# A decoder layer on one core: ACT scales the first output tiles between its two last small operations instead of behind them

### What does this kernel compute?

```python
def _L0_ffn_ref(x, A, B, Wr):            # LORA_R = 16, TOP_K = 2, SCALE = 4
    flat = x.reshape(-1, orig_shape[-1])
    logits = flat @ Wr.T
    topk_vals, topk_idx = jax.lax.top_k(logits, TOP_K)
    ...
    gates = jax.nn.softmax(sparse, axis=-1)
    mid = jnp.einsum('tf,erf->ter', flat, A)
    all_deltas = jnp.einsum('ter,eor->teo', mid, B) * SCALE
    delta = jnp.sum(gates[:, :, None] * all_deltas, axis=1)
    return delta.reshape(*orig_shape[:-1], -1)
...
x = x + _L0_ffn_ref(_layernorm(x, axis=-1), L0_ffn_A, L0_ffn_B, L0_ffn_Wr)
```

### What does the change do?

On ACT, the four scalings (`ffn_scale`, the body of the old loop) stand no longer behind all else. Scaling 0 comes between the first copy of the gates and the second exponential, scalings 1 and 2 between that exponential and the second copy, and scaling 3 behind it. The waits and operands of each instruction are the same; no other engine's program changes.

```diff
             ffn_copy_xT(6, 7)
-            ffn_gT_hi(0)
-            ffn_exp(1)
-            ffn_gT_hi(1)
-            for n in range(UTILES):
+            def ffn_scale(n):
                 act.wait_ge(f_y, n + 1)
                 act.wait_ge(f_scale, 1)
                 act.activation(y_scaled[:, n, :], FFN_Y[n][:, :], ACT.Copy, scale=g_scale[:, n:n + 1]).then_inc(f_scaled, 1)
+
+            ffn_gT_hi(0)
+            ffn_scale(0)
+            ffn_exp(1)
+            ffn_scale(1)
+            ffn_scale(2)
+            ffn_gT_hi(1)
+            ffn_scale(3)
```

### What did one profiled run look like?

The page is one execution under the profiler, slowest core; times in us unless marked ns, Lnnn a source line. Parts: engine busy times, 40 slices in busy tenths (PEclk is TensorE's granted clock), DMA queues, the critical chain, the costliest instruction groups (busy, mean ns, idle before and its releaser), DMA issues.

```text
span 600.0 us, 9386 instructions
## 1 busy us (share of the span) xinstructions
PE 567.5 (95%) x2978; PEld 470.2 (78%) x2978; DVE 483.9 (81%) x843; ACT 299.5 (50%) x611; POOL 253.1 (42%) x207
## 2 busy tenths in 40 slices
PE   6989999999959999999999999999999999999793
PEld 5977888887747888888788888888888888888682
DVE  5888777858688879797887979879797887979954
ACT  4453243344476456645735754563674565465512
POOL 0353514115347338515634841652483176144113
PEclk9999999999978999999999999999999999999998
DMA  8951515074702090164219017232811912340003
GB/s 301 338 165 48 159 37 175 28 202 79 202 1 106 2 209 36 70 107 102 105 24 185 35 70 130 80 105 48 161 54 51 155 55 105 70 70 0 2 1 140
DMA packets 65803, 60.17 MB, mean 100 GB/s; under 512 B 6836, under 2 KB 52148, under 8 KB 65784
## 3 DMA queue, kind: packets, MB, share of 16 engines
q1 hardware_dynamic: 65784, 59.93, 38.8%
HBM read 45.76 MB, written 10.49 MB: 94 GB/s over the span
## 4 chain that ended last, share of the span: by engine, by line
PE 62%; DVE 17%; issue 11%; ACT 4%; POOL 4%; DMA 0%; POOLq 0%; DVEq 0%; SPq 0%; ACTq 0%
PE bank L462 18%; PE bank L463 17%; PE bank L464 17%; PE bank L649 4%; PE bank L666 3%; DVE xacc L1047 2%; ACT rope_tmp L787 2%; DVE mid_lo L1047 2%; PE bank L468 1%; DVE rope_tmp L1047 1%; PE bank L732 1%; DVE q_mem L1047 1%; DVE pT_second L1047 1%; DVE turned L1047 1%; DVE bank L1047 1%
## 5 line engine op out<-in xcount | busy, mean ns | idle before, releaser
L787 ACT ACTIVATE rope_tmp<-bank 64x512 f32<-64x512 f32 x160 | 95.0, 594 | 126.1 <-PE bank L464 95.5
L1610 POOL TENSOR_TENSOR rope_tmp<-rope_tmp,sinT 128x512 f32<-128x512 f32 x64 | 82.1, 1291 | 115.8 <-ACT rope_tmp L787 115.8
L462 PE MATMUL bank<-wide_hi,mid_hi 128*128 128x512 f32 x320 | 125.1, 391 | 2.1 <-DVE rope_tmp L1047 1.6
L463 PE MATMUL bank<-wide_lo,mid_hi 128*128 128x512 f32 x320 | 124.6, 389 | 0.0
L464 PE MATMUL bank<-wide_hi,mid_lo 128*128 128x512 f32 x320 | 124.5, 389 | 0.0
L462 PE MATMUL bank<-xnT_hi,wide_hi 128*128 128x512 f32 x256 | 102.2, 399 | 0.3 <-POOL wide_lo L1550 0.3
L463 PE MATMUL bank<-xnT_lo,wide_hi 128*128 128x512 f32 x256 | 100.1, 391 | 0.0
L464 PE MATMUL bank<-xnT_hi,wide_lo 128*128 128x512 f32 x256 | 99.7, 390 | 0.0
L1550 POOL TENSOR_TENSOR wide_lo<-raw,wide_hi 128x512 fp32r<-128x512 f32 x64 | 85.2, 1365 | 33.4 <-ACT wide_hi L787 33.4
L1047 DVE TENSOR_TENSOR rope_tmp<-bank,cosT 128x512 f32<-128x512 f32 x80 | 55.1, 688 | 49.6 <-ACT rope_tmp L787 49.3
L462 PEld LDWEIGHTS bank<-wide_hi,mid_hi 128*128 128x128 f32 x320 | 60.1, 188 | 15.6 <-DVE rope_tmp L1047 2.2
(11 more groups left out here) (137 smaller groups left out, 946.3 us busy)
## 6 DMA issues: line engine op xcount, KB each, us to landing
late<-v_scratch SPq DMA_DIRECT2D x64, 256.0 KB, 6.4
raw<-in_L_xattn_Wq SPq DMA_DIRECT2D x8, 1024.0 KB, 9.4
raw<-in_L_xattn_Wo SPq DMA_DIRECT2D x8, 1024.0 KB, 5.0
v_scratch<-turned SPq DMA_DIRECT2D x16, 256.0 KB, 2.6
v_scratch<-pT_second SPq DMA_DIRECT2D x16, 256.0 KB, 3.0
k_rot<-k_rot SPq DMA_DIRECT2D x7, 512.0 KB, 3.0
raw<-in_ctx SPq DMA_DIRECT2D x8, 256.0 KB, 4.0
q_mem<-in_L_xattn_Wv SPq DMA_DIRECT2D x4, 512.0 KB, 5.9
```

The costliest lines, as they stand in the source:

```text
L462: pe.matmul(dst, lhs[0], rhs[0], start=first, stop=False)
L463: pe.matmul(dst, lhs[0], rhs[1], start=False, stop=False)
L787: return act.activation(dst, src, ACT.Copy)
L1610: pool.tensor_tensor(swapped[:, b, :], swapped[:, b, :], sinT[:, t * UTOK:(t + 1) * UTOK], ALU.mult).then_inc(rope_sin, 1)
```

### What were the times without the change?

| what | value |
|---|---|
| time, median of 3 runs | 604.24 us (604.13 to 604.31) |
| the profiled execution: time, span | 601.8 us, 600.0 us |
| busy: PE, DVE, ACT, POOL | 567.5, 483.9, 299.5, 253.1 us |
| second copy of the gates on ACT (`ffn_gT_hi(1)`) starts | 588.59 us |
| DMA in 596 to 597 us | 385 GB/s |

### Faster or slower?

Run time stayed within half a per cent, down by 0.38%.

The changed kernel takes 601.47 us (median of 22 runs, 598.94 to 604.01) against 604.15 us for the kernel before (22 runs beside them): a ratio of 0.9962 with a 95% interval of 0.9947 to 0.9977. That is 2.7 us less by the medians, and 1.4 to 3.2 us less by the interval.

What follows compares the result with a forecast made beforehand. The prediction took the tail as bounded by ACT's scalings, POOL's adds and SP's in-order stores over the first four tiles. With the last stores about 2.8 us earlier, it subtracted 2.7 from 604.24: 601.5 us, range 600.9 to 602.4.

Steps and rivals of the forecast that it cites:

- The chain and its sum: First four tiles: scalings on ACT, adds on POOL, stores in tile order; POOL starts near 587.0, adds end near 592.0.
- scalings 1 and 2 fit in ahead of the gates' second copy: On ACT, these two scalings fit between the second exponential's end near 587.1 and the gates' copy at 588.59.
- The step that failed: DVE's small gate operations beside POOL's adds: no stretch expected, since DVE's tile results ran beside the adds at 0.68 us each.
- a cost of at most 0.1 us, for the later exponential: Second exponential waits for one scaling of about 0.6 us, ends near 587.1; DVE wants it at 587.24.
- some 0.6 us of slack: DVE's results, finished at 593.25, could be some 0.6 us later before setting the last store, near 593.9.
- the prediction's shift: Tile 3's store and the last store both move about 2.8 us earlier, the last from 596.67 to near 593.9.
- The strongest way to a slower kernel: DVE's small gate operations, stretched over 3.4 us by POOL's adds, give about 605 us; chance of slower by over 0.2%: 0.02.

Runs made afterwards that it cites:

- the one run in which DVE started 0.02 us ahead: The changed kernel with the second exponential put ahead of the first scaling on ACT; 601.87 us, ratio 0.9955 to the kernel before.

### Why was the prediction right, and where its path was not?

Instants in this section count from the start of the second group's logits on DVE, which the change does not touch; from there to the end the old kernel took 14.24 us (the tail).

**The main cause.** The kernel became 2.7 us faster because POOL gets its first tile 2.78 us earlier (1.29 instead of 4.07 us) and then never waits: its last add ends at 6.29 instead of 9.04 us, and the last store goes out at 8.46 instead of 10.91 (in a second profile of the changed kernel, in which TensorE's clock did not fall). Before, the finished tiles 4 to 7 stood behind tile 3 in the queue of stores. Storing the tiles of the old kernel about in the order in which they come ready, with nothing moved on ACT, gave 601.79 us, 0.9963 of the old kernel, and a tail of 12.62 us. So the queue behind tile 3 was a real cost, 1.62 us of the tail; then the stores themselves, at 377 to 387 GB/s without a pause over the last five full us, set the end. Getting the tiles finished earlier does more: the tail of the changed kernel is 11.78 us in its first profile and 11.55 in the second.

**The chain and its sum.** The prediction took the chain of scalings, adds and stores from the old trace and expected the last add near 592.0 in the time of that trace, 6.24 us into this stretch. It came at 6.29 in one execution and 6.31 in another. The 2.7 us of gain predicted are the 2.68 us of the medians; the interval of the ratio allows 1.4 to 3.2 us, so a match this close is in part luck.

**All three scalings were needed.** The prediction let scalings 1 and 2 fit in ahead of the gates' second copy. With scaling 0 alone moved, POOL did one add and then waited 2.45 us, and the kernel took 603.87 us, a ratio of 1.0002 to before.

**The step that failed: nothing for DVE's small operations beside POOL.** The prediction gave DVE a cost of at most 0.1 us, for the later exponential, and that part was right: the operation that makes the chosen gates starts at 1.49 us instead of 1.48. But it also said that POOL's adds would not stretch DVE's small operations, because DVE's big tile results ran beside the adds at 0.68 us each. In the changed kernel the operation that makes the chosen gates, 128x16 elements and 0.18 us long before, takes 1.11 us. The exponential is not the reason: with it just as late, but POOL held until that operation was done, it took 0.18 us. POOL's add is the reason: one unused add put into the old kernel stretched the same operation to 1.03 us, until the add ended. A memset at that place, which only writes SBUF, left it at 0.17 us. And with one of its inputs moved to PSUM it took 0.17 us beside the same add.

The Trainium skill, "SBUF — State Buffer", section "Who interferes with whom", says that a DVE instruction with two inputs in SBUF contends with a GpSimd instruction that reads SBUF, and not with one that only writes it. These runs agree on both: 1.03 us beside an add, 0.17 us beside a memset. The evidence used in the prediction was of the wrong kind: DVE's tile results read one tensor from PSUM and one from SBUF.

**Why the sum held all the same.** The stretch delays DVE's tile 7 by 0.94 us in the second profile (8.43 instead of 7.49 us). The prediction gave it some 0.6 us of slack before it would set the last store, so it overran: the last store went out at 8.46 us where the prediction's shift puts it at 8.14. Most of the 0.3 us came back at the end: the span ended 3.09 us after the last store instead of 3.33, with the last stores 0.6 to 0.7 us apart instead of 0.5. That wider spacing left less to move behind the last one is the likely reason, not a tested one. Here the sum was lucky: it counted neither the overrun nor what made up for it. Without the collision but with the old order of stores the end was no earlier to speak of: 11.47 us with the input in PSUM, 11.55 us with the collision. Two limits lay side by side, the queue behind tile 3 and DVE's tile 7: with the collision gone the queue set the end, with the last store at 8.14 us, and only the new order of stores on top of that brought the end to 10.88 us. The new order with the collision left in was not run.

**The strongest way to a slower kernel** that was named, DVE's gate operations stretched by POOL, is the mechanism that did occur, at 0.93 us (1.11 - 0.18), and 0.27 us more in the operation that makes the scales (0.43 - 0.16), where over 3.4 us was needed. It was named and then discounted for the wrong reason.

**What was left to gain.** With the input in PSUM and the stores in the order of finished tiles, next to the change, the kernel took 600.83 and 600.92 us in two sets of runs. With tile 3 also given to DVE, in a gap of its own, it took 600.09 us (ratio to before 0.9925, 0.9906 to 0.9944). That is 4.0 us below the old kernel in the same set, and 1.6 us below the changed kernel's 601.68. The intervals of these versions overlap or touch that of the changed kernel (0.9940 to 0.9978); it is the tails, 10.9 and 10.28 us against 11.55, that set them apart.

### What carries over to other kernels?

When finished tiles are stored by one queue, look at the order first: a store that waits holds back all behind it, and changing that order alone gave 0.9963 here, where the move on ACT gave 0.9962. Then look at the rate: once the tiles are there, their stores take their own time. When a change makes POOL run beside DVE, do not ask whether some DVE operation ran well beside POOL, but whether one with the same places of its inputs did: the one with two from SBUF waited until the add ended, with one from SBUF and one from PSUM it did not. And where single executions differ by more than the change, measure from an instruction that it does not touch to the end.

### What did the runs show of the hardware?

A DVE operation of 0.17 us with two inputs from SBUF took 1.1 us when a POOL add of 1.25 us started 0.2 us ahead of it, and 0.17 us in the one run in which DVE started 0.02 us ahead. The scale operation, also with two inputs from SBUF, showed the same at 0.43 us instead of 0.16, and at 0.58 and 0.38 us in the two runs in which the chosen gates escaped. With the input in PSUM it took 0.16 us though an add was running, but it started only 0.11 us before that add ended (591.61 + 1.27 - 592.77). In the changed kernel DVE's sum and reciprocal, with one input, ran beside POOL's second add at their usual 0.16 and 0.18 us.

The granted TensorE clock in the last products was not the same in two executions of one kernel. PE sat idle for 1.24 and 1.22 us ahead of them in both. The rows of the windows (PE, weight loads, DVE, ACT, POOL: busy us and instructions; then the clock, the DMA share and GB/s) of the first:

```profile
592.00:593.00 1.00, 0.00 (x0) 0.00 (x0) 0.41 (x3) 1.00 (x2) 1.00 (x2) 1.00 0.49 180
593.00:594.00 1.00, 0.82 (x2) 0.67 (x3) 0.36 (x2) 0.15 (x1) 1.00 (x2) 0.68 0.61 227
594.00:595.00 1.00, 1.00 (x4) 0.79 (x3) 0.74 (x1) 0.00 (x0) 0.50 (x1) 0.50 0.70 262
```

And of the second, at the same products:

```profile
594.00:595.00 1.00, 0.09 (x1) 0.12 (x2) 0.65 (x2) 0.89 (x2) 0.99 (x2) 1.00 0.50 184
595.00:596.00 1.00, 1.00 (x5) 0.82 (x6) 0.45 (x2) 0.00 (x0) 1.00 (x1) 1.00 0.51 191
```

In the first the clock stood at 0.50, the level of 1.2 GHz, and a matmul of 512 columns took 0.63 us; in the second it stayed at 1.00, 2.4 GHz, and a matmul took 0.39 to 0.40 us. Of DVE's delay in the first (9.35 against 7.49 us) 0.92 us go with that clock, and only 0.23 us of the end. The clock also fell to 0.50 with the unused add in the old kernel and with one scaling moved alone, both with the stretched operation and idle stretches of 1.17 to 1.24 us on PE; so it fell in three of the four executions of that kind. In the old kernel, with PE idle for 0.30 and 1.23 us there, it stood at 1.00 through those products. Why it stayed up in one of the four was not tried.
